# ScalarE scales all four tiles of a group in a row in the edge stage of a two-layer graph network

## The chip, the cores and the metric

One core of one Trainium2 chip runs the whole program. The metric is the device time of one execution in microseconds (us). All times below come from three timed runs of the kernel before and from one profiled execution of it.

## What is computed

The reference is a two-layer graph transformer on 1250 nodes with 512 features: per layer a message passing part over 41,250 edges, an attention part and a feed-forward part with experts. The change touches only the message passing of the first layer. Cut to that:

```python
edge_dst, edge_src = (edge_index[0], edge_index[1])
pd0 = p0[edge_dst]
ip1 = jnp.einsum('eum,eum->eu', p1[edge_dst], p1[edge_src]) / 3.0
s0 = jnp.concatenate([pd0, pd0, ip1], axis=-1)
...
w = ssp(edge_attr @ W_f1) @ W_f2 * (ssp(s0 @ W_s1) @ W_s2)
w1, w2, w3, w4 = jnp.split(w, 4, axis=-1)
x0e, x1e = split_irreps(x[edge_src])
sh0, sh1 = (edge_sh[:, 0], edge_sh[:, 1:4])
out0 = w1 * x0e * sh0[:, None] + w4 * (jnp.einsum('eum,em->eu', x1e, sh1) / jnp.sqrt(3.0))
...
```

The messages of all edges are then summed by node. `sh1` holds three numbers per edge; multiplying vectors of an edge by them is the scaling of the title.

## The kernel before

The program runs its stages one after another. The edge stage, `stage_edges`, stands between the mixer of layer one and the output of the message passing, and takes about 1.25 of the 3.03 ms. It sorts the edges into 90 groups of 512 (`GROUPS`), each held as four tiles `j` = 0 to 3 of 128 edges. All engines run the same loop over the groups `c`, each in an order written out by hand in its own `step`; only semaphores tie them.

For one group this is the way of the data, with the tiles' names as the trace prints them (with `edge_` before them):

- **SyncE** loads `rec` (line 795), 40 numbers per edge: features, ids, the three numbers of `sh1` in columns 33 to 35.
- **GpSimd** (POOL) turns the ids to integers (line 821), then issues four indirect gathers of destination rows into `at_d` (line 827, a ring of two groups), and four of source rows into `at_s` (line 835, a ring of three groups). Ahead of the source gathers of group g it waits for three things of group g - 3, whose place it overwrites: `scaled_set` (ScalarE has scaled all four tiles), `y_set` (VectorE has made its products from them) and `joined` (TensorE has used the join columns).
- **VectorE** multiplies source and destination vectors (`multiply`, line 1077), which waits for both gathers.
- **TensorE** turns that product (line 855), and multiplies it and the turned features with the first weights (lines 873, 875).
- **ScalarE** takes the softplus apart into magnitude, exponential and logarithm (lines 977, 981, 985), **VectorE** puts it together (`soften`, line 1081).
- **TensorE** makes the edge weights in two halves `h` (tiles h and h + 2) into the PSUM tiles `wa` and `wb` (lines 888, 892); **ScalarE** copies `wa` out (`keep_weights`, lines 992 and 993), and **VectorE** multiplies it with `wb` (`weigh`, line 1100).
- **VectorE** makes for each half the weighted scalar features (`vectors`, line 1105, semaphore `vec_set`), and **ScalarE** scales this and the three vector features of each tile by `sh1` into `scaled` (`scale`, three instructions of line 1006 for each tile, twelve for each group). `scale(j)` waits for the half j % 2 of `vec_set`.
- **VectorE** adds and weighs dot products from `scaled` (lines 1118, 1122, 1126), adds them to the message (line 1132), and **TensorE** sums messages and scaled vectors by node (`sum_up`, lines 918 and 919), behind the wait for `msg_set` of line 1132.
- Beside this TensorE counts pairs of nodes (`join`, lines 902 and 907), and ScalarE copies these counts out once per group (`keep_joins`, line 1013).

Group c's work is spread over neighbouring steps. On TensorE the step of c turns and prepares group c + 1, makes the second half of c's weights, sums group c - 1, and between the two parts of that sum makes the first half of the weights of c + 1. On ScalarE the step of c goes: scale tiles 1 and 3 of group c - 1; take c + 1's features; copy its turned product; copy the second weights of c; the softplus of c + 1; scale tiles 0 and 2 of c; copy c's joins; copy the first weights of c + 1. VectorE's step of c begins with the product of c + 1 (line 1077), then `weigh` of half 0 of c, which needs the first weights that ScalarE copied at the end of its step before.

Of the kernel before, what the change touches and what calls it, by code (L numbers as in the profile page):

```python
# [390 lines left out]
LAST = TILES - 1  # L391
# [319 lines left out]
def stage_edges(nc, k, w, table_d, table_s, records, acc, pairs, w_next):  # L711
# [9 lines left out]
    with ExitStack() as ctx:  # L721
# [42 lines left out]
        LAST = GROUPS - 1  # L764
# [24 lines left out]
        with nc.Block() as block:  # L789
# [160 lines left out]
            def _(act):  # L950
# [6 lines left out]
                def take_drivers(i, c):  # L957
                    places = drivers[:, :, :, :].rearrange("p t q f -> p q t f")
                    act.wait_ge(rec_in[c % RINGR], rec_turns(i, c) * 16)
                    act.activation(places[:, :, :, 0:32], rec[:, c % RINGR, :, 0:32].rearrange("p (q t) f -> p q t f", t=2),  # L960
                                   ACT.Copy)
                    act.wait_ge(d_in[c % RINGD], d_turns(i, c) * (16 * G))
                    act.activation(places[:, :, :, 32:64],
                                   at_d[:, c % RINGD, :, 384:416].rearrange("p (q t) f -> p q t f", t=2),
                                   ACT.Copy).then_inc(drivers_set, 1)

                def keep_inner(i, c):
                    act.wait_ge(inner_turned, i * BODY + (c + 1))
                    act.activation(innerT[:, :], turn[:, :], ACT.Copy).then_inc(inner_kept, 1)

                def keep_drivers(i, c):
                    act.wait_ge(drivers_turned, i * BODY + (c + 1))
                    act.activation(driversT[:, :], turn[:, 0:256], ACT.Copy).then_inc(drivers_kept, 1)

                def magnitude(i, c):
                    act.wait_ge(pre_filled, i * BODY + (c + 1))
                    act.activation(soft[:, :], turn[:, 256:512], ACT.Abs).then_inc(mag_set, 1)
# [9 lines left out]
                def keep_weights(i, c, h):  # L987
                    act.wait_ge(wa_filled, i * (BODY * 2) + (2 * c + h + 1))
                    act.wait_ge(ww_set, i * (BODY * 2) + (2 * c + h + 2))
                    for q in range(PAIRS):  # L990
                        j = 2 * q + h
                        act.activation(wa_sb[:, q, 0:256], wa[:, q, 0:256], ACT.Copy, scale=rec[:, c % RINGR, j, 32:33])  # L992
                    act.activation(wa_sb[:, :, 256:512], wa[:, :, 256:512], ACT.Copy).then_inc(wa_kept, 1)  # L993

                def spread_out(i, c):
                    act.wait_ge(one_set, i * BODY + (c + 1))
                    act.wait_ge(sums_filled, i * BODY + (c + 1))
                    act.activation(spread[:, c % 2, :, :], one_d[:, c % 2, :, :], ACT.Copy).then_inc(spread_set, 1)

                def scale(i, c, j, first=False):  # L1000
                    act.wait_ge(vec_set, i * (BODY * 2) + (2 * c + j % 2 + 1))
                    if j == 0 and not first:
                        act.wait_ge(sums_filled, i * BODY + (c + 1))
                    units = at_s[:, c % RINGS, j, 0:HOT].rearrange("p (n u) -> p n u", u=MUL)
                    for m in range(3):
                        done = act.activation(scaled[:, c % 2, j, m, :, :], units[:, 1 + m:5:3 - m, :], ACT.Copy,  # L1006
                                              scale=rec[:, c % RINGR, j, 33 + m:34 + m])
                    return done

                def keep_joins(i, c):  # L1010
                    act.wait_ge(joined, i * BODY + (c + 1 + RINGS))
                    act.wait_ge(pairs_added, i * BODY + (c + 1))
                    act.activation(joins_sb[:, :], joins[0:P, 0:HALVES], ACT.Copy).then_inc(joins_kept, 1)

                def step(i, c, first, last):
                    if not first:
                        scale(i, c - 1, 1)
                        scale(i, c - 1, 3).then_inc(scaled_set, 1)
                    if not last:
                        take_drivers(i, c + 1)  # L1020
                        keep_inner(i, c + 1)
                    keep_weights(i, c, 1)
                    if not last:
                        keep_drivers(i, c + 1)
                    spread_out(i, c)
                    if not last:
                        magnitude(i, c + 1)
                        exponential(i, c + 1)
                        logarithm(i, c + 1)
                    scale(i, c, 0, first)  # L1030
                    scale(i, c, 2)
                    keep_joins(i, c)
                    if not last:
                        keep_weights(i, c + 1, 0)

                take_drivers(0, 0)
                keep_inner(0, 0)
# [3 lines left out]
                logarithm(0, 0)  # L1041
                keep_weights(0, 0, 0)
                steps(act, step)
                scale(0, LAST, 1)
                scale(0, LAST, 3).then_inc(scaled_set, 1)

            @block.vector
            def _(dve):
# [1984 lines left out]
```

## Time and profile before

| what | us |
|---|---|
| median of 3 runs | 3033.36 |
| the runs | 3031.9, 3033.36, 3041.3 |
| the profiled execution | 3031.7 |
| its span in the trace | 3029.8 |
| stretch from the first steady step of the edge stage to its last product (line 1077) | 1205.0 |

The span is what the trace shows from its first to its last instruction; 1.9 us of the profiled execution lie outside it. In the rows further down an engine's "busy" is the time in which it executed something; the bracket at the end of a timeline row is the idle time just before it and who ended it. "issue" there means that the profile saw nothing that the engine waited for. Matmuls overlap each other, so that TensorE's busy share is not a measure of its peak.

### The profile page before, as it was taken

How to read it: one execution, taken by the hardware profiler on the slowest of the kernel's cores; microseconds unless marked ns; L12 is line 12 of the kernel's file. 1: busy time of each engine (PE TensorE's matmuls, PEld its weight loads, DVE VectorE, ACT ScalarE, POOL GpSimd, SP SyncE). 2: the span in 40 equal slices, each digit the busy share in tenths (PEclk: the TensorE clock that was granted, in tenths of full speed). 3: DMA queues.
4: the chain of work that ended last, by engine and by line, in shares of the span. 5: the costliest groups of instructions: out<-in, count | busy, mean ns of one | idle time of the engine just before them, and what ended most of it. 6: DMA issues, size and time to landing. Idle time of an engine off the chain costs nothing. (4 is left out here: it accounts for less than half of the span.)

```text
span 3029.8 us, 40106 instructions
## 1 busy us (share of the span) xinstructions
PE 2664.5 (88%) x12633; PEld 1393.2 (46%) x12633; DVE 1748.9 (58%) x2675; ACT 1404.8 (46%) x3277; POOL 1529.0 (50%) x1471
## 2 busy tenths in 40 slices
PE   1699996699999999999999987989998699999956
PEld 1543332344444444444444446733333346778633
DVE  7222234588888888888888874334443623034522
ACT  1112220577777878777777871113332201255310
POOL 4777775676676777667676630346774000000033
PEclk9899998799999999999999997999999799999968
DMA  4411102777777777777777745179896500000445
GB/s 132 134 51 34 34 22 64 241 248 235 253 239 242 247 241 250 236 248 244 239 252 235 243 146 165 32 279 336 319 323 216 141 0 1 1 1 2 139 155 165
DMA packets 195559, 513.99 MB, mean 170 GB/s; under 512 B 49905, under 2 KB 72845, under 8 KB 195453
## 3 DMA queue, kind: packets, MB, share of 16 engines
q0 software_dynamic: 116176, 334.46, 33.8%
q1 hardware_dynamic: 79277, 178.15, 17.2%
q8 instruction: 62, 1.02, 0.1%
q14 instruction: 44, 0.36, 0.0%
HBM read 544.06 MB, written 46.97 MB: 195 GB/s over the span
## 5 line engine op out<-in xcount | busy, mean ns | idle before, releaser
L827 POOL DMA_INDIRECT edge_at_d<-table_d,edge_ids x360 | 468.2, 1301 | 166.3 <-issue 91.8
L835 POOL DMA_INDIRECT edge_at_s<-table_s,edge_ids x360 | 372.5, 1035 | 215.2 <-ACT edge_scaled L1006 119.1
L1006 ACT ACTIVATE edge_scaled<-edge_at_s,edge_rec 128x256 f32<-128x256 f32 x1080 | 449.3, 501 | 0.0
L918 PE MATMUL edge_sums<-edge_msg,edge_spread 128*125 128x512 f32 x720 | 386.1, 618 | 16.2 <-DVE edge_msg L1132 7.6
L688 POOL DMA_INDIRECT records<-records_rec,records_slot x323 | 325.3, 1007 | 108.4 <-issue 95.1
L919 PE MATMUL edge_sums<-edge_scaled,edge_spread 128*125 128x384 f32 x720 | 292.9, 489 | 0.0
L2672 POOL MEMSET switch_none<- 16x128 f32 x1 | 0.2, 195 | 563.2 <-POOLq L1592 563.2
L1100 DVE TENSOR_TENSOR edge_ww<-edge_wb,edge_wa_sb 128x1024 f32<-128x1024 f32 x180 | 219.7, 1220 | 24.8 <-ACT edge_wa_sb L993 16.9
L919 PEld LDWEIGHTS edge_sums<-edge_scaled,edge_spread 128*125 128x125 f32 x720 | 136.2, 189 | 175.5 <-issue 175.5
L1077 DVE TENSOR_TENSOR edge_at_s<-edge_at_s,edge_at_d 128x1536 f32<-128x1536 f32 x90 | 158.4, 1760 | 92.9 <-DMA edge_at_s<-table_s,edge_ids 92.6
L888 PE MATMUL edge_wa<-edge_out_w,edge_hidden 32*128 32x512 f32 x720 | 205.3, 646 | 3.6 <-DVE edge_hidden L1081 3.6
L892 PE MATMUL edge_wb<-edge_out_w,edge_hidden 32*128 32x512 f32 x720 | 205.3, 646 | 0.0
L855 PE MATMUL edge_turn<-k_ident,edge_at_s 128*128 128x128 f32 x1080 | 139.7, 280 | 73.1 <-DVE edge_at_s L1077 72.5
L992 ACT ACTIVATE edge_wa_sb<-edge_wa,edge_rec 128x256 f32<-128x256 f32 x360 | 151.2, 471 | 102.3 <-PE edge_wa L888 102.3
L918 PEld LDWEIGHTS edge_sums<-edge_msg,edge_spread 128*125 128x125 f32 x720 | 121.4, 188 | 156.8 <-issue 108.6
L855 PEld LDWEIGHTS edge_turn<-k_ident,edge_at_s 128*128 128x128 f32 x1080 | 121.7, 144 | 120.7 <-DVE edge_at_s L1077 77.9
L1443 DVE TENSOR_SCALAR mix_probs<-mix_dots 125x417 f32<-125x417 f32 (+1 forms) x120 | 71.1, 593 | 153.4 <-PE mix_dots L1302 153.4
L1111 DVE TENSOR_TENSOR edge_msg<-edge_ww,edge_at_s 128x1536 f32<-128x1536 f32 x90 | 157.5, 1750 | 0.0
L907 PE MATMUL edge_joins<-edge_at_s,edge_one_d 128*125 128x512 bf16 x720 | 150.6, 312 | 0.0
L1396 ACT ACTIVATE mix_probs<-mix_dots 125x417 f32<-125x417 f32 (+1 forms) x120 | 62.3, 519 | 162.3 <-PE mix_dots L1302 162.3
L2165 DVE TENSOR_SCALAR experts_e<-experts_e 128x256 f32<-128x256 f32 x52 | 16.8, 324 | 183.3 <-ACT experts_e L2142 183.3
L1302 PE MATMUL mix_dots<-mix_qk 64*125 64x417 f32 (+1 forms) x480 | 115.9, 560 | 0.9 <-DVE mix_qk L1433 0.8
(422 smaller groups left out, 5135.5 us busy)
## 6 DMA issues: line engine op xcount, KB each, us to landing
experts_mat<-in_L_ffn_w_dram SPq DMA_DIRECT2D x54, 1024.0 KB, 9.0
ffn_mat<-in_L_ffn_w_dram SPq DMA_DIRECT2D x42, 1024.0 KB, 9.0
sw_switch<-in_L_ffn_expert_w_dram SPq DMA_DIRECT2D x16, 1024.0 KB, 9.8
edge_rec<-records SPq DMA_DIRECT2D x90, 80.0 KB
records_rec<-in_edges_dram POOLq DMA_DIRECT2D x9, 660.0 KB, 4.3
edge_at_d<-table_d,edge_ids POOLq DMA_INDIRECT x360
edge_at_s<-table_s,edge_ids POOLq DMA_INDIRECT x360
records<-records_rec,records_slot POOLq DMA_INDIRECT x323
```

What stands on the lines that cost most here:

```text
L688: pool.indirect_dma_start(out=self.records, out_offset=bass.IndirectOffsetOnAxis(ap=self.slot[:, n:n + 1], axis=0), in_=self.rec[:, b, f, ...
L827: pool.indirect_dma_start(out=at_d[:, rd, j, :], out_offset=None, in_=table_d, in_offset=bass.IndirectOffsetOnAxis(ap=ids[:, rr, j, 0:1], ...
L835: pool.indirect_dma_start(out=at_s[:, rs, j, :], out_offset=None, in_=table_s, in_offset=bass.IndirectOffsetOnAxis(ap=ids[:, rr, j, 1:2], ...
L855: done = pe.matmul(turn[:, j * 128:(j + 1) * 128], at_s[:, c % RINGS, j, 512 + m * MUL:512 + (m + 1) * MUL], k.ident[:, :], start=(m == 0) ...
L888: done = pe.matmul(wa[:, q, :], hidden[rows, c % 2, cols], out_w[rows, :], start=True, stop=True)
L892: done = pe.matmul(wb[:, q, :], hidden[rows, c % 2, cols], out_w[rows, :], start=True, stop=True)
L918: pe.matmul(sums[0:P, :], spread[:, c % 2, j, :], msg[:, c % 2, j, :], start=(j == 0), stop=False)
L919: done = pe.matmul(sums[0:P, MUL:D], spread[:, c % 2, j, :], scaled[:, c % 2, j, :, 1, :], start=False, stop=(j == G - 1))
L1006: done = act.activation(scaled[:, c % 2, j, m, :, :], units[:, 1 + m:5:3 - m, :], ACT.Copy, scale=rec[:, c % RINGR, j, 33 + m:34 + m])
L1077: dve.tensor_tensor(pair, pair, at_d[:, c % RINGD, :, 0:384], ALU.mult).then_inc(prod_set, 1)
L1100: dve.tensor_tensor(ww[:, c % 2, two, :], wb[:, :, :], wa_sb[:, :, :], ALU.mult).then_inc(ww_set, 1)
L1111: dve.tensor_tensor(msg[:, b, :, MUL:D].rearrange("p j (m u) -> p j m u", m=3), ww[:, b, :, MUL:2 * MUL].unsqueeze(2).to_broadcast([128, G ...
```

## The change

Each group's scaling is now done in one piece. On ScalarE, `scale` of tiles 1 and 3 is called right behind `scale` of tiles 0 and 2 in the same step, and no longer at the start of the next. The copy of the next group's first weights (`keep_weights(i, c + 1, 0)`) now follows the twelve scalings, and the copy of the joins comes last. The two calls behind the loop, for the last group, go. No instruction is added or left out, no size changes, and the code of the other engines stays as it is.

```diff
                 def step(i, c, first, last):
-                    if not first:
-                        scale(i, c - 1, 1)
-                        scale(i, c - 1, 3).then_inc(scaled_set, 1)
                     if not last:
                         take_drivers(i, c + 1)
                         keep_inner(i, c + 1)
...
                         logarithm(i, c + 1)
                     scale(i, c, 0, first)
                     scale(i, c, 2)
-                    keep_joins(i, c)
+                    scale(i, c, 1)
+                    scale(i, c, 3).then_inc(scaled_set, 1)
                     if not last:
                         keep_weights(i, c + 1, 0)
+                    keep_joins(i, c)
 
                 take_drivers(0, 0)
...
                 steps(act, step)
-                scale(0, LAST, 1)
-                scale(0, LAST, 3).then_inc(scaled_set, 1)
```

On ScalarE, from the logarithm of one step to the copy of the turned product in the next, inside the loop. Before:

```order
L985 ACTIVATE edge_soft<-edge_soft,k_half 128x256
L1006 ACTIVATE edge_scaled<-edge_at_s,edge_rec 128x256 x6
L1011 REGISTER_ALU
L1013 ACTIVATE edge_joins_sb<-edge_joins 125x625
L989 REGISTER_ALU
L992 ACTIVATE edge_wa_sb<-edge_wa,edge_rec 128x256 x2
L993 ACTIVATE edge_wa_sb<-edge_wa 128x2x256
L1006 ACTIVATE edge_scaled<-edge_at_s,edge_rec 128x256 x6
L960 ACTIVATE edge_drivers<-edge_rec 128x2x2x32
```

The same place of the changed kernel:

```order
L985 ACTIVATE edge_soft<-edge_soft,k_half 128x256
L1006 ACTIVATE edge_scaled<-edge_at_s,edge_rec 128x256 x12
L989 REGISTER_ALU
L992 ACTIVATE edge_wa_sb<-edge_wa,edge_rec 128x256 x2
L993 ACTIVATE edge_wa_sb<-edge_wa 128x2x256
L1011 REGISTER_ALU
L1013 ACTIVATE edge_joins_sb<-edge_joins 125x625
L960 ACTIVATE edge_drivers<-edge_rec 128x2x2x32
```

The second six scalings moved ahead of the weights' copy and the joins' copy, and those two changed places; what stands before the logarithm and behind the joins is as it was. VectorE, TensorE, GpSimd and SyncE have the same rows in the same order in both kernels.

## Rows read from the trace of the kernel before

**Rows 1.** The page: the span, and each engine's busy time.
```profile
span 3029.8 us, 40106 instructions
...
PE 2664.5 (88%) x12633; PEld 1393.2 (46%) x12633; DVE 1748.9 (58%) x2675; ACT 1404.8 (46%) x3277; POOL 1529.0 (50%) x1471
```

**Rows 2.** The edge stage as one stretch: engines, TensorE's clock, DMA share, GB/s.
```profile
582.60:1787.60 1205.00, 1125.86 (x5501) 554.75 (x5500) 1041.88 (x1290) 953.05 (x2319) 838.29 (x771) 1.00 0.74 243
```

**Rows 3.** The same stretch by lines: count, busy, mean ns, idle before, releasers.
```profile
L1077 DVE TENSOR_TENSOR edge_at_s<-edge_at_s,edge_at_d 128x1536 f32<-128x1536 f32 x86 | 151.4, 1760 | 75.5 <-DMA edge_at_s<-table_s,edge_ids 75.2
...
L827 POOL DMA_INDIRECT edge_at_d<-table_d,edge_ids x342 | 450.4, 1317 | 158.2 <-issue 87.9 <-POOL edge_ids L821 69.4 <-ACT edge_scaled L1006 0.9
L835 POOL DMA_INDIRECT edge_at_s<-table_s,edge_ids x344 | 354.2, 1030 | 202.6 <-ACT edge_scaled L1006 111.1 <-issue 91.6
```

**Rows 4.** The same stretch, waits: in total, times, longest.
```profile
PE edge_turn L855 <- DVE edge_at_s L1077: 31.6, 43, 1.6
```

**Rows 5.** Timeline of TensorE, one step: start, duration, what, idle before.
```profile
1219.08 0.65 PE L873 MATMUL edge_turn<-edge_driversT,edge_from_drivers 64*64 64x256 f32 x4 [0.43 <-ACT edge_driversT L973]
...
1220.83 1.09 PE L918 MATMUL edge_sums<-edge_msg,edge_spread 128*125 128x512 f32 x2
...
1228.18 1.47 PE L855 MATMUL edge_turn<-k_ident,edge_at_s 128*128 128x128 f32 x12
...
1232.59 0.65 PE L873 MATMUL edge_turn<-edge_driversT,edge_from_drivers 64*64 64x256 f32 x4 [0.42 <-ACT edge_driversT L973]
```

**Rows 6.** Timeline of ScalarE in that step.
```profile
1221.22 0.51 ACT L985 ACTIVATE edge_soft<-edge_soft,k_half 128x256 f32<-128x256 f32 x1
1221.64 2.49 ACT L1006 ACTIVATE edge_scaled<-edge_at_s,edge_rec 128x256 f32<-128x256 f32 x6
1224.03 0.67 ACT L1013 ACTIVATE edge_joins_sb<-edge_joins 125x625 int32<-125x625 f32 x1
1225.26 0.84 ACT L992 ACTIVATE edge_wa_sb<-edge_wa,edge_rec 128x256 f32<-128x256 f32 x2 [0.55 <-PE edge_wa L888]
1225.99 0.60 ACT L993 ACTIVATE edge_wa_sb<-edge_wa 128x512 f32<-128x512 f32 x1
1226.46 2.50 ACT L1006 ACTIVATE edge_scaled<-edge_at_s,edge_rec 128x256 f32<-128x256 f32 x6
1228.86 0.30 ACT L960 ACTIVATE edge_drivers<-edge_rec 128x128 f32<-128x128 f32 x1
```

**Rows 7.** Timeline of VectorE around it.
```profile
1220.00 0.68 DVE L1132 TENSOR_TENSOR edge_msg<-edge_msg,edge_last_part 128x512 f32<-128x512 f32 x1
...
1224.11 1.75 DVE L1111 TENSOR_TENSOR edge_msg<-edge_ww,edge_at_s 128x1536 f32<-128x1536 f32 x1
1226.29 1.76 DVE L1077 TENSOR_TENSOR edge_at_s<-edge_at_s,edge_at_d 128x1536 f32<-128x1536 f32 x1 [0.43 <-DMA edge_at_s<-table_s,edge_ids]
1227.97 1.22 DVE L1100 TENSOR_TENSOR edge_ww<-edge_wb,edge_wa_sb 128x1024 f32<-128x1024 f32 x1
...
1231.48 0.69 DVE L1126 TENSOR_TENSOR edge_last_part<-edge_ww,edge_dot 128x512 f32<-128x512 f32 x1
1232.37 1.22 DVE L1100 TENSOR_TENSOR edge_ww<-edge_wb,edge_wa_sb 128x1024 f32<-128x1024 f32 x1 [0.20 <-DVE edge_last_part L1126]
```

**Rows 8.** Timeline of GpSimd around it.
```profile
1215.42 0.94 POOL L835 DMA_INDIRECT edge_at_s<-table_s,edge_ids  x1 [1.83 <-ACT edge_scaled L1006]
...
1224.34 2.34 POOL L827 DMA_INDIRECT edge_at_d<-table_d,edge_ids  x1 [1.83 <-issue]
1226.99 1.88 POOL L827 DMA_INDIRECT edge_at_d<-table_d,edge_ids  x1 [0.30 <-issue]
...
1230.43 0.95 POOL L835 DMA_INDIRECT edge_at_s<-table_s,edge_ids  x1 [0.30 <-issue]
```

**Rows 9.** Timeline of GpSimd, an earlier stretch: first source gathers, four steps apart.
```profile
977.97 1.13 POOL L835 DMA_INDIRECT edge_at_s<-table_s,edge_ids  x1 [0.46 <-issue]
...
1033.62 0.98 POOL L835 DMA_INDIRECT edge_at_s<-table_s,edge_ids  x1 [0.61 <-issue]
```

## The prediction

> **What bounds the kernel now.** I read the page first. TensorE is busy for 88% of the span, all other engines for 46 to 58% [rows 1]. That average says little about one stage, so I then took the edge stage alone, the only one that the change touches: from the product of the fourth group (line 1077) to that of the last, 1205.0 us with TensorE's clock granted in full, 1.00, and the DMA engines at 0.74 [rows 2]. The stretch holds 86 of these products, one for each step [rows 3], so a step takes 1205.0 / 86 = 14.01 us on average.
>
> Next, the lines and the waits of that stretch. VectorE's product waits 75.2 us for source rows still on their way [rows 3]; TensorE, behind it, stands idle for 31.6 us in 43 of the 86 steps [rows 4]. GpSimd in turn holds the source gathers back for 111.1 us until ScalarE has scaled the group whose place they take [rows 3]. That is a loop: scaling complete, gathers, landing, product, TensorE's turn, softplus, scaling.
>
> Last, the timelines, to see how short a step can be. From 1219.08 to 1232.59, from one line 873 to the next, TensorE does a step in 13.51 us [rows 5]. It waits for no product in it. Of the 86 steps some 30 take 13.50 to 13.54 us like this one; they alternate with steps of 14.2 to 15.2 us. Only one near the end is below 13.5. So **13.51 us is TensorE's own pace**, and 14.01 - 13.51 = 0.50 us a step, 0.50 x 86 = 43 us in all, is what late source rows cost. That is more than the 31.6 us of its plain idle time, because a late product also stretches the 12 turns that follow it.
>
> **Part 1: the last six scalings come earlier.** In this step ScalarE finishes the logarithm at 1221.73, scales six from 1221.64 until the next instruction begins at 1224.03, so 2.39 us, copies joins, waits 0.55 us for the weights, copies these until 1226.59, and scales the other six from 1226.46 until 1228.96 [rows 6]. In the new order twelve follow each other: 1221.64 + 2.39 + 2.50 = 1226.53. The group's release comes 1228.96 - 1226.53 = 2.4 us earlier. Tiles 1 and 3 need VectorE's second `vectors`, which comes right behind its soften at the logarithm's end, some 1.5 us before the seventh scaling; I cost that wait at nothing.
>
> What is last then for the gathers? Of their other two conditions, the products of line 1111 end at 1224.11 + 1.75 = 1225.86 [rows 7], still 0.7 us before 1226.53, and the joins are long done. So scaling stays the last releaser, and the whole 2.4 us count, as long as GpSimd is free. When it did wait, the source gathers began at 1215.42 [rows 8], and the product that needed them began at 1226.29 after waiting for them [rows 7]: 10.87 us from first gather to product. The other waited cases of the stretch lie between 9.9 and 11.8 us. In the new order, a release at 1226.53 plus 0.8 us (what lies between a release and the gather now) gives a first gather at 1227.3 and rows there at 1227.3 + 10.87 = 1238.2. At TensorE's pace the products of line 1111 end at 1225.86 + 13.51 = 1239.37, and only then can line 1077 run. So 1.2 us of slack stand where 0.87 us of mean wait (75.2 / 86) stood; even the longest landing, 11.8 us, just fits. **Gain of this part: up to 0.50 us a step.**
>
> **Part 2: the first weights' copy comes later.** It began at 1225.26 and would now begin at 1226.44, where the twelfth scaling lets go; its 0.55 us of waiting is swallowed. It takes 1225.99 + 0.60 - 1225.26 = 1.33 us, so it ends at 1227.77 instead of 1226.59 [rows 6]. Who waits? VectorE's `weigh` (line 1100). Today the product of line 1077 covers it: `weigh` began at 1227.97, behind the product, though the copy had been done for 1.4 us [rows 7]. With rows in time, the product would run from 1225.86 and `weigh` could start at 1227.5; the copy allows it from about 1227.77 + 0.2 = 1227.97. That is the very time of today. The cover is therefore used up, with nothing over.
>
> Does 1227.97 hold TensorE at 13.51 us? From `weigh` at 1227.97 VectorE goes on without a gap until line 1126 ends at 1232.17, and its second `weigh` then waited 0.20 us for exactly that [rows 7]. In the step before, the message of line 1132 ended at 1220.68 [rows 7] and TensorE's sum began at 1220.83 [rows 5], 0.15 us behind it. So the message is what starts the sum, and the first `weigh` sits at the edge: each 0.1 us by which it starts later than 1227.97, 0.21 us before TensorE's turn at 1228.18 [rows 5], adds up to 0.1 us to each step. Bounds: nothing (the tie holds, as in this row) and 0.1 us (two instruction hand-overs in a row that I can't see in this order). I take 0.03 us, near the row itself: 0.03 x 86 = 3 us lost.
>
> **Part 3: joins last, calls behind the loop gone.** The joins' copy takes 0.67 us and ends near 1228.4 instead of 1224.7 [rows 6]. TensorE needs its place for the next group's joins only behind its turn and its second weights, over 2 us after 1228.18, and VectorE adds it later still: nothing. The features' copy behind it starts at 1228.3 instead of 1228.86 [rows 6], so ScalarE is no later for the turned product. At the ends of the stage stand two steps where no product covers the weights' copy, and where the first and last scalings come earlier: between -2.4 and +2.4 us in all, taken as 0. SyncE's record loads also hang on the release, six groups ahead; they only come earlier.
>
> **GpSimd and the port.** The gathers have a mean of 1.317 us for destination and 1.030 us for source rows, though the shortest take 0.94 [rows 3, 8]. The rows show why: one from 1224.34 ends at 1226.68, which is 0.82 us behind the end of line 1111 at 1225.86, and the next ends at 1228.87, again 0.82 us behind the end of line 1077 at 1228.05 [rows 7, 8]. A gather that meets a long VectorE instruction waits for its end. In the new order the source gathers begin near 1227.3, four of them and the conversion take some 5.9 us, and the destination gathers fall from 1233.2 to about 1238.5, while the long pair of lines 1111 and 1077 runs from 1237.6 to 1241.1. Mostly they miss it, at about 11.7 us for GpSimd's round against 13.51. The Trainium skill, page "SBUF — State Buffer", section "Who interferes with whom", says that a VectorE instruction with two SBUF inputs contends with a GpSimd one that reads SBUF, and that the second to issue blocks; the trace agrees, by those 0.82 us. The same section infers from a probe that such an instruction doesn't hold up descriptor generation; by that GpSimd's round would be fixed and the first rival below would have no chance, which the two rows speak against.
>
> **The rivals.**
>
> *GpSimd becomes the bound.* From 977.97 to 1033.62 it made four rounds in 55.65 us, 13.91 each, without one wait for ScalarE [rows 9]: there its destination gathers kept meeting the long pair, and its round was as slow as the loop. If the new phase falls back into that pattern, the step stays at 13.91: (14.01 - 13.91) x 86 = 9 us, 3025. If it does in half of the steps, 13.7 and 3007. Against it: in that pattern the source gathers start about 1.2 us after TensorE's turn, and I expect them 0.9 us before it, where the neighbouring rows have rounds of 11.3 to 12 us.
>
> *The late weights decide, and it is slower.* Place: `weigh` of half 0. Price: 8.6 us for each 0.1 us past the tie. It breaks even where `weigh` starts 0.50 us later than 1227.97 against TensorE's step. If the second `vectors` or the longer row of waits held the twelfth scaling back by 0.7 us, the step would be 14.21: 3033.4 + 17 = 3050. For it speaks that the cover is used up; against it, that every duration in the chain comes from rows of the same instructions.
>
> *It doesn't do what it says.* The gathers go on starting when they did, since something else releases them (GpSimd itself, `y_set`): 3033. Speaking for it are the rows where a gather started without a wait for ScalarE, as at 1230.43 [rows 8].
>
> **How the numbers follow.** 43 - 3 = 40 us. The profiled execution took 3031.7 us, and would take 2992; against the median of 3033.4 this is **2993 us**. I give this case 0.77, with a range of its own from 2984 (all 43 us and both ends well, and a little of the turns' time on top) to 3003 (0.15 us lost per step). GpSimd as the bound has 0.13, of which 0.09 lies between 3005 and 3024; no effect 0.04; late weights and slower 0.06. The range of 8 in 10 goes from 2984 to 3014, well into the half-way case of GpSimd. A measurement of this kernel can tell about 0.3%, 9 us, from no change. Faster by more than that: 0.77 + 0.09 = 0.86; within it: 0.04 + 0.04 = 0.08; slower: 0.06.
>
> **What would show it.** Right: 86 products in about 1164 us; line 1077's wait for the DMA from 75 us to under 15; TensorE's wait for it gone; a new wait of line 1100 for ScalarE's line 993, 0.3 to 0.5 us in nearly every step; GpSimd waiting for scaling in nearly every step; all steps alike, without the alternation. Wrong: line 1077 still waiting as long (landing, not start, was the limit); TensorE idle before line 918 (the tie was missed); destination gathers of 2 us everywhere (GpSimd's round).

## The result and the profile after

| | kernel before | changed kernel |
|---|---|---|
| median, us | 3033.64 (4 runs, 3031.9 to 3041.3) | 2989.47 (4 runs, 2988.96 to 2996.63) |
| ratio to before | | 0.9869, 95% interval 0.9849 to 0.9889 |
| profiled execution, us | 3031.7 | 2988.96 |
| span, us | 3029.8 | 2987.1 |

The changed kernel is faster by 1.3%, and 42.7 us shorter in span. In VectorE's part of the program its line numbers are 3 lower than before: the product is line 1074, `weigh` 1097, the long product of the messages 1108, the message's last sum 1129.

The page of the changed kernel, its span and engines, beside [rows 1]:

```profile
span 2987.1 us, 40092 instructions
...
PE 2656.3 (89%) x12633; PEld 1402.0 (47%) x12633; DVE 1744.7 (58%) x2675; ACT 1395.0 (47%) x3277; POOL 1420.9 (48%) x1471
```

TensorE's, VectorE's and ScalarE's busy times moved by 10 us or less. GpSimd's fell by 108 us, with the same count of instructions; this comes back below.

The same stretch as in [rows 2], from the fourth group's product to the last (length; busy time of TensorE, its weight loads, VectorE, ScalarE and GpSimd; granted clock, DMA share, GB/s):

```profile
577.60:1738.60 1161.00, 1114.76 (x5504) 560.15 (x5503) 1038.35 (x1291) 944.50 (x2322) 732.11 (x769) 1.00 0.76 252
```

1161.0 / 86 = 13.50 us a step, where it was 14.01. That is 44.0 us. The clock is 1.00 in both, so it has no part in it. The stretch by lines, which answers [rows 3]:

```profile
L827 POOL DMA_INDIRECT edge_at_d<-table_d,edge_ids x340 | 367.4, 1081 | 157.8 <-issue 69.5 <-POOL edge_ids L821 69.4 <-PE edge_joins L907 18.9
...
L835 POOL DMA_INDIRECT edge_at_s<-table_s,edge_ids x344 | 347.6, 1011 | 264.8 <-ACT edge_scaled L1006 181.0 <-issue 83.5 <-ACT edge_drivers L963 0.3
...
L1074 DVE TENSOR_TENSOR edge_at_s<-edge_at_s,edge_at_d 128x1536 f32<-128x1536 f32 x86 | 150.6, 1751 | 0.0
```

The last row is the plainest sign: VectorE's product waited 75.2 us for source rows, and now waits for nothing. (The number behind the last bar is the idle time before it.) GpSimd's wait for the scaling rose from 111.1 to 181.0 us, and it is now a regular 2.3 us in 78 of 86 steps instead of an alternation. The destination gathers fell from 1317 to 1081 ns each, since they now mostly miss VectorE's long pair of instructions (1108 and 1074).

The same stretch's waits, of which the first rows answer [rows 4]; TensorE's wait of 31.6 us for the product is no longer in the list:

```profile
POOL edge_at_s L835 <- ACT edge_scaled L1006: 181.0, 78, 2.5
...
DVE edge_ww L1097 <- ACT edge_wa_sb L993: 48.3, 154, 0.6
...
PE edge_sums L918 <- DVE edge_msg L1129: 0.4, 1, 0.4
```

`weigh` (line 1097) has the new wait: it waited 9.1 us in 22 places before and 48.3 us in 154 now. There are only 86 steps, so this row adds up two waits. The first `weigh` of a step waits in 85 steps, 32.5 us in all or 0.38 us each; this is the tie that the prediction spoke of. The second `weigh`, which needs ScalarE's copy of the second weights, waits in 69 steps for 15.8 us; all 22 waits of before were its. TensorE shows neither as a wait. The second one comes back below.

One step's timelines follow. It runs from TensorE's line 873 at 1219.19 to the next at 1232.69, 13.50 us; the step of [rows 5] began 0.11 us earlier by the clock, which is to be added when the two are compared. ScalarE, beside [rows 6]:

```profile
1221.33 0.51 ACT L985 ACTIVATE edge_soft<-edge_soft,k_half 128x256 f32<-128x256 f32 x1
1221.75 4.89 ACT L1006 ACTIVATE edge_scaled<-edge_at_s,edge_rec 128x256 f32<-128x256 f32 x12
1226.54 0.81 ACT L992 ACTIVATE edge_wa_sb<-edge_wa,edge_rec 128x256 f32<-128x256 f32 x2
1227.26 0.58 ACT L993 ACTIVATE edge_wa_sb<-edge_wa 128x512 f32<-128x512 f32 x1
1227.73 0.68 ACT L1013 ACTIVATE edge_joins_sb<-edge_joins 125x625 int32<-125x625 f32 x1
1228.30 0.31 ACT L960 ACTIVATE edge_drivers<-edge_rec 128x128 f32<-128x128 f32 x1
```

The twelve scalings end at 1226.64. Less the 0.11 us, that is the predicted 1226.53, so the second `vectors` held nothing up. VectorE and TensorE, beside [rows 7] and [rows 5]:

```profile
1220.11 0.68 DVE L1129 TENSOR_TENSOR edge_msg<-edge_msg,edge_last_part 128x512 f32<-128x512 f32 x1
...
1224.24 1.75 DVE L1108 TENSOR_TENSOR edge_msg<-edge_ww,edge_at_s 128x1536 f32<-128x1536 f32 x1
1225.90 1.75 DVE L1074 TENSOR_TENSOR edge_at_s<-edge_at_s,edge_at_d 128x1536 f32<-128x1536 f32 x1
1227.96 1.22 DVE L1097 TENSOR_TENSOR edge_ww<-edge_wb,edge_wa_sb 128x1024 f32<-128x1024 f32 x1 [0.30 <-ACT edge_wa_sb L993]
```

```profile
1219.19 0.65 PE L873 MATMUL edge_turn<-edge_driversT,edge_from_drivers 64*64 64x256 f32 x4 [0.43 <-ACT edge_driversT L973]
...
1220.35 0.48 PE L907 MATMUL edge_joins<-edge_at_s,edge_one_d 128*125 128x512 bf16 x2
1220.94 1.10 PE L918 MATMUL edge_sums<-edge_msg,edge_spread 128*125 128x512 f32 x2
...
1228.29 1.47 PE L855 MATMUL edge_turn<-k_ident,edge_at_s 128*128 128x128 f32 x12
...
1232.69 0.65 PE L873 MATMUL edge_turn<-edge_driversT,edge_from_drivers 64*64 64x256 f32 x4 [0.43 <-ACT edge_driversT L973]
```

The product now follows line 1108 at once. The message of line 1129 ends at 1220.79, and TensorE's sum (line 918) starts at 1220.94, 0.15 us behind it, as in the kernel before. GpSimd, beside [rows 8]:

```profile
1213.95 1.00 POOL L835 DMA_INDIRECT edge_at_s<-table_s,edge_ids  x1 [2.33 <-ACT edge_scaled L1006]
...
1223.77 1.37 POOL L827 DMA_INDIRECT edge_at_d<-table_d,edge_ids  x1 [0.30 <-issue]
1227.45 1.03 POOL L835 DMA_INDIRECT edge_at_s<-table_s,edge_ids  x1 [2.31 <-ACT edge_scaled L1006]
```

The first source gather starts 0.81 us behind the last scaling (predicted 0.8). Its round is 13.50 us less 2.31 of waiting, 11.2 us.

**Where the 42.7 us are.** The 86 steps gave 43.9 us. From the stage's first product to its fourth it took 39.17 us instead of 42.35 (-3.2), and from the last product to the next stage's first matmul 47.22 instead of 49.84 (-2.6). The stage began 1.8 us earlier, so the next one began 51.6 us earlier. Of this, 8.9 us are lost again over the stages behind, in which not a line has changed. In a second traced execution of the same kernel (e1_again) the next stage began 46.6 us earlier and 2.4 us were lost; that span was 44.2 us below the one before. So how the gain divides between the stages differs between executions of one kernel; what is behind the 8.9 us of this one was not traced further.

### The profile page after: what moved, and what is told of

It reads as the page before. It is cut to its first block and busy times, and to the rows that moved or that the text cites. A ratio compares the mean times of both kernels' runs of the same rounds, so it can differ in the third digit from the quotient of the medians.

```text
span 2987.1 us, 40092 instructions
## 1 busy us (share of the span) xinstructions
PE 2656.3 (89%) x12633; PEld 1402.0 (47%) x12633; DVE 1744.7 (58%) x2675; ACT 1395.0 (47%) x3277; POOL 1420.9 (48%) x1471
## 3 DMA queue, kind: packets, MB, share of 16 engines
q8 instruction: 62, 1.02, 0.1%
## 5 line engine op out<-in xcount | busy, mean ns | idle before, releaser
L835 POOL DMA_INDIRECT edge_at_s<-table_s,edge_ids x360 | 364.0, 1011 | 274.1 <-ACT edge_scaled L1006 185.7
L827 POOL DMA_INDIRECT edge_at_d<-table_d,edge_ids x360 | 387.4, 1076 | 166.6 <-issue 74.1
L1006 ACT ACTIVATE edge_scaled<-edge_at_s,edge_rec 128x256 f32<-128x256 f32 x1080 | 440.1, 494 | 0.0
```

Source lines behind the costliest of these rows:

```text
L827: pool.indirect_dma_start(out=at_d[:, rd, j, :], out_offset=None, in_=table_d, in_offset=bass.IndirectOffsetOnAxis(ap=ids[:, rr, j, 0:1], ...
L835: pool.indirect_dma_start(out=at_s[:, rs, j, :], out_offset=None, in_=table_s, in_offset=bass.IndirectOffsetOnAxis(ap=ids[:, rr, j, 1:2], ...
```

## The experiments

Kernels of one batch ran on the same chip and are compared with the kernel before on that chip. Step lengths are means over TensorE's first line 873 of each steady step, from the trace of each; a spread is their standard deviation.

### Batch 1: is it the release, and how much of it is needed?

The kernel before took 3032.3 us here (median of 13 runs).

**e1_again**, the changed kernel once more.

> The changed kernel once more, for a second trace of the stages behind the edge stage. In the first trace the edge stage (first product to the next stage's first matmul) was 49.7 us shorter than before, yet the span only 42.7 us: from the next stage on 9.4 us came back. If that is chance of the execution, the later stages here stand nearer to those of the kernel before, and the time lies within 2980 to 2997. If the change brings it on, the same 9 us show again in the same stages, and the time is 2989 again. Steps of 13.50 us either way.

2991.08 us, ratio 0.9864, interval 0.9847 to 0.9880; step 13.503 us with a spread of 0.01. The result repeats.

**e2_joins_between**: the early release is kept, but the joins' copy stands ahead of the weights' copy, which so comes 0.6 us later.

```diff
                     scale(i, c, 3).then_inc(scaled_set, 1)
+                    keep_joins(i, c)
                     if not last:
                         keep_weights(i, c + 1, 0)
-                    keep_joins(i, c)
```

> Twelve scalings in a row as in the changed kernel, but the joins' copy (0.68 us) ahead of the weights' copy. Release and gathers stay as after the change; the first weigh comes 0.57 us later. Theory of the tie, as the prediction put it (each 0.1 us late costs up to 0.1 us per step): steps of 14.0 to 14.1 us, 3033 to 3040. Theory of the tie over two steps: weigh, dots, second weigh, message and sum stretch from one step into the next and decide only over two, so half the delay counts: 13.75 to 13.8, near 3013. Rival, VectorE has slack: 2989.

3016.45 us, ratio 0.9938 (0.9919 to 0.9957); step 13.784 us. Sixty per cent of the gain is gone, by one copy of 0.68 us in the wrong place. VectorE's timeline and TensorE's, one step of e2:

```profile
1219.46 1.23 DVE L1097 TENSOR_TENSOR edge_ww<-edge_wb,edge_wa_sb 128x1024 f32<-128x1024 f32 x1 [0.97 <-ACT edge_wa_sb L993]
```

```profile
1210.04 0.65 PE L873 MATMUL edge_turn<-edge_driversT,edge_from_drivers 64*64 64x256 f32 x4 [0.45 <-ACT edge_driversT L973]
```

`weigh` starts 9.42 us behind line 873, where it was 8.77 us (1227.96 - 1219.19) in the changed kernel: 0.65 us later. The step grew by 0.28 us, not quite half of that. By the order of the instructions, the chain from `weigh` runs through the dots and the second `weigh` to the message and TensorE's sum, that is from one step into the next, and comes back to the weights' copy two steps on. A delay in it is then shared by two steps. The joins' copy keeps ScalarE for 0.57 us (1228.30 - 1227.73 in the changed kernel's row), and half of that is the 0.28 us measured. That the time fits is shown; the chain itself is read from the program.

**e3_late_release**: the changed kernel, but the source gathers also wait until ScalarE has taken up the next group's features, which stands some 2 us behind the twelfth scaling, about where the release was before.

```diff
                     pool.wait_ge(joined, i * BODY + (c + 1))
+                    pool.wait_ge(drivers_set, i * BODY + (c + 2))
```

> ScalarE's order as in the changed kernel, but GpSimd's source gathers also wait until ScalarE has taken the next group's features (line 963), which comes about where the release stood before the change. Theory of the release: product waits for source rows come back (60 to 80 us), steps alternate again, 3022 to 3036. Rival, the gain comes from ScalarE's order itself (a swallowed wait, joins out of the way) or from another phase of VectorE: 2989 to 2995.

3028.12 us (10 runs), ratio 0.9984 (0.9966 to 1.0001); step 13.93 us. Nearly all of the gain is gone, with everything else of the change in place. Its waits in the stretch 620 to 1720:

```profile
POOL edge_at_s L836 <- ACT edge_drivers L964: 79.9, 42, 2.9
...
DVE edge_at_s L1075 <- DMA edge_at_s<-table_s,edge_ids: 60.2, 66, 2.4
```

The wait for source rows is back, and with it the alternation of steps (13.93 with a spread of 0.50). This is the experiment that makes the cause shown and not argued.

**e4_nine_ahead**: nine scalings, the weights' copy, then the last three scalings. Weights come 1.2 us earlier, the release 1.3 us later than in the changed kernel.

```diff
                     scale(i, c, 1)
-                    scale(i, c, 3).then_inc(scaled_set, 1)
                     if not last:
                         keep_weights(i, c + 1, 0)
+                    scale(i, c, 3).then_inc(scaled_set, 1)
```

> Nine of the twelve scalings (tiles 0, 2, 1) ahead of the weights' copy, tile 3 behind it, joins last. The release comes 1.2 us earlier than before the change instead of 2.4, the weights' copy where it was before the change. Theory: rows arrive just in time for TensorE's 13.50 us, steps of 13.50 to 13.65, 2989 to 3002. If the late weights, not TensorE, hold the changed kernel's step at 13.50, this one is faster than it, 2975 to 2985. If the gain goes with the release in proportion, half of it: 3010.

2999.82 us, ratio 0.9893 (0.9876 to 0.9909); step 13.55 us with a spread of 0.22. Its waits, 620 to 1720:

```profile
POOL edge_at_s L835 <- ACT edge_scaled L1006: 127.2, 68, 1.9
...
DVE edge_at_s L1074 <- DMA edge_at_s<-table_s,edge_ids: 11.6, 25, 2.0
```

Half of the earlier release already brings most of the gain. Source rows are late in 25 steps still. Earlier weights give nothing back: the undisturbed steps stay at 13.50 us. The reason stands in one step of this run, on VectorE, ScalarE and TensorE:

```profile
1218.08 1.21 DVE L1097 TENSOR_TENSOR edge_ww<-edge_wb,edge_wa_sb 128x1024 f32<-128x1024 f32 x1
...
1222.93 1.23 DVE L1097 TENSOR_TENSOR edge_ww<-edge_wb,edge_wa_sb 128x1024 f32<-128x1024 f32 x1 [0.65 <-ACT edge_wa_sb L993]
1224.07 0.68 DVE L1129 TENSOR_TENSOR edge_msg<-edge_msg,edge_last_part 128x512 f32<-128x512 f32 x1
```

```profile
1222.13 0.60 ACT L993 ACTIVATE edge_wa_sb<-edge_wa 128x512 f32<-128x512 f32 x1
```

```profile
1224.90 1.09 PE L918 MATMUL edge_sums<-edge_msg,edge_spread 128*125 128x512 f32 x2
```

The first `weigh` no longer waits, but the second one does: it stands idle for 0.65 us until 0.20 us behind the end of ScalarE's copy of the second weights (1222.73). The message then ends at 1224.75, and TensorE's sum starts 0.15 us later. TensorE makes the second weights right behind its turn, so this is a chain that TensorE closes with itself in every step: sum, turn, second weights, their copy, second `weigh`, message, sum. The same 0.20 us stand between that copy and the second `weigh` in 85 of the 86 steps of the changed kernel and in 76 of the 86 of the kernel before. In e2 this wait is gone, because there the late first `weigh` came last.

### Batch 2: what holds the step at 13.50?

The kernel before took 3029.6 us here (6 runs).

**e5_joins_last**: the kernel before with the joins' copy alone moved, behind the weights' copy. The scalings stay apart.

```diff
                     scale(i, c, 2)
-                    keep_joins(i, c)
                     if not last:
                         keep_weights(i, c + 1, 0)
+                    keep_joins(i, c)
```

> The kernel before, with only the joins' copy moved behind the next weights' copy; scalings as before. ScalarE then waits longer for the weights, which TensorE fills no sooner, so the second scalings and the release stay where they were. Theory: 3033, within 5 us. Rival, the 0.68 us of the joins on ScalarE's way matter: 3010 to 3020.

3055.14 us, ratio 1.0089 (1.0061 to 1.0117): slower, which the expectation missed. Its waits, 620 to 1720:

```profile
POOL edge_at_s L835 <- ACT edge_scaled L1006: 149.7, 71, 3.6
...
ACT edge_wa_sb L992 <- PE edge_wa L888: 129.2, 155, 1.4
...
DVE edge_at_s L1077 <- DMA edge_at_s<-table_s,edge_ids: 85.0, 71, 2.1
```

In the old order the joins' copy filled the time in which ScalarE has to wait for the weights anyway, and its place was free. Moved, it leaves that gap empty (ScalarE's wait for line 888) and stands ahead of the second six scalings, so that the release comes 0.6 us later (7.8 us behind the logarithm's end, 7.2 before). The step is 14.22 us. With the three other cases that makes a row: release 2.4 us earlier, 13.50 us a step; about 1.2 us earlier, 13.55; unchanged, 14.01; 0.6 us later, 14.22. While rows are late, the step follows the release at somewhat over a third of it (0.46 us for 1.2, 0.21 for 0.6); once they are in time it doesn't. A third is what the ring of three groups suggests, since the gathers of group g wait for the scaling of group g - 3 and the loop so closes over three steps; no run changed the length of the ring.

**e6_dots_first**: the changed kernel, with VectorE's last addition to the message (line 1129) ahead of its second `weigh`, which takes 1.22 us.

```diff
-                    weigh(i, c, 1, c < 2)
                     if not first:
                         add_dots(i, c - 1)
+                    weigh(i, c, 1, c < 2)
```

> The changed kernel, and VectorE adds the dots (line 1129) ahead of its second weigh instead of behind it. The message is then ready 1.3 us earlier than TensorE's sum can begin. Theory: the sum begins right behind the joins, 0.1 us earlier, steps of 13.4, 2980. Rival, nothing held by the message: 2989. Other side: the second weigh is 0.4 us later and holds TensorE's next weights: above 3000.

2959.44 us, ratio 0.9772 (0.9747 to 0.9797), a larger gain than was expected. The step is 13.24 us. One step of e6, TensorE and VectorE:

```profile
1221.70 0.48 PE L907 MATMUL edge_joins<-edge_at_s,edge_one_d 128*125 128x512 bf16 x2
1222.02 1.08 PE L918 MATMUL edge_sums<-edge_msg,edge_spread 128*125 128x512 f32 x2
```

```profile
1220.62 0.69 DVE L1129 TENSOR_TENSOR edge_msg<-edge_msg,edge_last_part 128x512 f32<-128x512 f32 x1
```

The sum of line 918 starts 0.32 us behind the last two joins of line 907; in the changed kernel it was 0.59 us (1220.94 - 1220.35). The message is done at 1221.31, 0.7 us ahead of it. So in the changed kernel, and in the fastest steps of the kernel before, **TensorE did wait for the message**, 0.27 us in each step. The trace hid that wait. TensorE's weight loads just ahead of the sum, first in the changed kernel, then in e6:

```profile
1220.91 0.29 PEld L918 LDWEIGHTS edge_sums<-edge_msg,edge_spread 128*125 128x125 f32 x2 [0.37 <-issue]
```

```profile
1221.97 0.30 PEld L918 LDWEIGHTS edge_sums<-edge_msg,edge_spread 128*125 128x125 f32 x2
```

An idle time of 0.37 us, put down to "issue", is gone once the message comes early. The edit takes the second `weigh`, and with it the wait for the second weights' copy, out of the message's way: e6 opens the chain that e4 showed.

**e8_joins_pair** asks the same from the other side: the changed kernel, with TensorE's joins of tile 3 moved from just ahead of that sum to before the hidden products. If the message is the limit, nothing may be gained, and the wait must come into view.

```diff
-                    join(i, c, (2,))
+                    join(i, c, (2, 3))
                     if not last:
                         hidden_products(i, c + 1)
-                    join(i, c, (3,))
```

> The changed kernel with only TensorE's joins of tile 3 moved ahead of the softplus' products. Theory: the sum behind them begins 0.15 us behind the message of line 1129, which does not move, so nothing is gained: 2989. Rival, the joins' place itself is what the step hangs on: 2952.

2986.05 us, ratio 0.9864 (0.9835 to 0.9893); the step stays at 13.503 us. TensorE's timeline and the waits of 620 to 1720:

```profile
1209.86 1.09 PE L918 MATMUL edge_sums<-edge_msg,edge_spread 128*125 128x512 f32 x2 [0.52 <-DVE edge_msg L1128]
```

```profile
PE edge_sums L918 <- DVE edge_msg L1128: 42.1, 81, 0.5
```

TensorE did that work earlier and then stood idle for the message, 0.52 us in each of 81 steps. That the message bound the changed kernel is shown twice.

**e7_dots_joins** does both, e6 and e8.

> As the run with the dots first, and TensorE makes the joins of tile 3 ahead of the softplus' products, where it stands idle 0.43 us for the copied features. Theory (TensorE's own row of work is the bound): that idle time is filled, steps of 13.05 to 13.15 us, 2950 to 2960. Rival: another engine's chain is as long, and little over 2980 is left of it.

2976.69 us, ratio 0.9831 (0.9802 to 0.9861): slower than e6 alone by 17 us, where a gain was expected. The step is 13.33 us with a spread of 0.23. GpSimd's timeline shows what came instead:

```profile
1228.73 1.96 POOL L827 DMA_INDIRECT edge_at_d<-table_d,edge_ids  x1 [0.30 <-issue]
...
1231.00 2.34 POOL L827 DMA_INDIRECT edge_at_d<-table_d,edge_ids  x1 [0.30 <-issue]
1233.64 0.95 POOL L835 DMA_INDIRECT edge_at_s<-table_s,edge_ids  x1 [0.30 <-issue]
```

The destination gathers meet VectorE's long instructions again, 1342 ns each in the mean instead of 1081, GpSimd doesn't wait for the scaling at 1233.64, and source rows are late once more. It is the rival "GpSimd becomes the bound", which the change itself avoided and the next step down ran into, though in part of the steps only: most still take 13.20 us.

### Batch 3: long instructions cut in two

The kernel before took 3031.11 us here (16 runs). "Cut" means that VectorE's two long instructions, the product of sources and destinations and the long product of the messages, each run as two of two tiles:

```diff
-                    dve.tensor_tensor(pair, pair, at_d[:, c % RINGD, :, 0:384], ALU.mult).then_inc(prod_set, 1)
+                    for a in (0, 2):
+                        done = dve.tensor_tensor(pair[:, a:a + 2, :], pair[:, a:a + 2, :],
+                                                 at_d[:, c % RINGD, a:a + 2, 0:384], ALU.mult)
+                    done.then_inc(prod_set, 1)
```

and the same for the long product.

**e9_dots_joins_split**: e7, cut.

> As the run with dots first and joins of tile 3 early (steps of 13.33 us, GpSimd never waiting for ScalarE, destination gathers of 1.34 us on average), and VectorE's two long instructions (lines 1077 and 1111 of the kernel before, 1.75 us each) are each cut into two of two tiles. Theory of the held-up gathers: none of 1.96 or 2.34 us is left, the mean falls to about 1.1 us, GpSimd's round to some 12.3 us, and the step to 13.05 to 13.15 us where TensorE or VectorE is the bound: 2950 to 2962. Rival, the gathers are slow for another reason (the DMA queues): same round, 2977, or slower by the two added instructions.

2963.91 us, ratio 0.9782 (0.9766 to 0.9798); e7's ratio was 0.9831. One of its lines, 620 to 1700:

```profile
L827 POOL DMA_INDIRECT edge_at_d<-table_d,edge_ids x327 | 358.8, 1097 | 152.3 <-issue 85.3 <-POOL edge_ids L821 67.0
```

From 1342 to 1097 ns: the cut does free the gathers, and GpSimd waits for the scaling again. But the step is 13.21 us, no shorter than e6's, where 13.05 to 13.15 had been expected. TensorE's weight loads say why (timeline of one step, and waits of 620 to 1700):

```profile
1215.63 1.29 PEld L855 LDWEIGHTS edge_turn<-k_ident,edge_at_s 128*128 128x128 f32 x12 [0.56 <-DVE edge_at_s L1074]
```

```profile
PEld edge_turn L855 <- DVE edge_at_s L1074: 45.9, 82, 0.6
```

The turn waits for VectorE's product, and not for rows. In e6, e9 and e11 (below) alike, the turn's first weight load starts 0.05 us behind the product's end in every step of the stretch, where in the changed kernel it starts 0.3 us behind. I read it as a second loop: softplus, `soften`, `vectors`, the long product, the product, TensorE's turn and its products for the next softplus. That these form the loop is argued from the order of the instructions; no run took it apart.

**e11_dots_split**: e6, cut.

> The run with the dots first (steps of 13.24 us), with the two long instructions cut. Theory: GpSimd then waits for ScalarE in most steps, its gathers fall to 1.1 us, and the step stays at TensorE's 13.21: within 5 us of that run, 2955 to 2962. If GpSimd's round was its bound: 2945 to 2952.

2959.11 us, ratio 0.9770 (0.9753 to 0.9786), and 13.214 us a step: the same as e6. Shorter gathers (1.09 us against 1.28) are worth nothing there, so GpSimd in e6 was close to the bound but not the bound. Its first source gather still started 0.81 us behind the last scaling in 73 of 81 steps, but mostly after only 0.65 us of idle time, where 0.30 us lie between any two gathers: some 0.35 us were left to it.

**e10_before_split**: the kernel before, cut.

> The kernel before, with only those two instructions cut in two each. In half of its steps GpSimd waited for ScalarE, in the others its own round of 13 to 14 us set the source gathers. Theory: the slow rounds shorten, but the release stays where it is (1.6 us behind TensorE's turn with the 0.8 us to the gather), so all steps come near 14.2 to 14.3 us, which is the release's loop: no gain, 3028 to 3045. Rival, the slow rounds were the cause of the lost 0.5 us: 2995 to 3015.

3031.14 us (10 runs), ratio 1.0001 (0.9987 to 1.0016): no gain, as expected, though the step is 13.95 us and not the 14.2 to 14.3 that the expectation had from the release's loop. Its lines, 620 to 1700:

```profile
L827 POOL DMA_INDIRECT edge_at_d<-table_d,edge_ids x311 | 352.8, 1135 | 143.3 <-issue 80.4 <-POOL edge_ids L821 62.9
L835 POOL DMA_INDIRECT edge_at_s<-table_s,edge_ids x309 | 314.1, 1016 | 237.5 <-ACT edge_scaled L1006 165.7 <-issue 71.8
```

Here the gathers are nearly as short as after the change (1.14 and 1.02 us against 1.08 and 1.01), and GpSimd waits for the scaling about as long in each step (165.7 us in some 78 steps, against 181.0 in 86), but the time is that of before. So shorter gathers alone bring nothing. e6 and e11 say the same of the early release: with it, 1.28 us and 1.09 us a gather give the same time. The changed kernel's shorter gathers are a side effect and not the source of its 43 us. In e7, where they take 1.34 us, rows come late again.

**e12_before_dots**: the kernel before with e6's edit.

> The kernel before, with only the dots ahead of the second weigh, which took 30 us off the changed kernel. Theory: here the source rows bind, so TensorE only waits longer for the product: 3025 to 3033. Rival, the two gains add up independently: 3003.

3022.25 us (7 runs), ratio 0.9968 (0.9955 to 0.9980); step 13.90. A little more than nothing: 9 us, which puts it just below the 3025 to 3033 expected. A row of its waits, 620 to 1720:

```profile
DVE edge_at_s L1077 <- DMA edge_at_s<-table_s,edge_ids: 64.3, 69, 2.3
```

The message's edit is worth 0.26 us a step behind the change and 0.1 us before it, since late rows still held most steps. Its fastest steps take 13.22 us, where those of the kernel before took 13.50: the message held those too. The gains are not additive but in series: the first bound has to go for the second to show.

## Why the prediction was right, and where its working was not

The forecast was 2993 us with a range of 2984 to 3014; 2989.47 us came out. By its own steps:

- **The loop over the release was the bound**: right, and shown by e3 (the release put back, the gain gone) and e5 (the release still later, slower than before). The release came exactly at 1226.53 by the old clock, the gather 0.81 us behind it, and the rows never late. The term of 43 us measured 43.9. One reading below it is slightly off: of the 77 waited cases the longest lies at 12.1 us from first gather to product and not at 11.8, which the slack of 1.2 us would just not have held.
- **"13.51 us is TensorE's own pace"**: wrong, with a harmless outcome. The step length was right because the fastest steps of the kernel before were already held by the same second bound, VectorE's message, and this bound stayed. But e6 ran at 13.24 us. The failing inference was "it waits for no product in it": no product delayed its turn, true, but it waited for the message, and the bracket said nothing of it. The same text, in Part 2, read the message as "what starts the sum" from 0.15 us between its end and the sum's start. The two sentences contradict each other, and I kept the wrong one for the floor. What sets the message was misread too: Part 2 has the second `weigh` waiting for line 1126 and so for the first `weigh`. In that step ScalarE's copy of the second weights ended at the same 1232.17, as this row of the kernel before shows, and over the stretch it is this copy that the second `weigh` follows (0.20 us behind it in 76 of 86 steps).

```profile
1231.57 0.60 ACT L993 ACTIVATE edge_wa_sb<-edge_wa 128x512 f32<-128x512 f32 x1
```

Had this been drawn through, the next 30 us could have been seen in advance.

- **The tie of the weights' copy**: the place and the moment were right (`weigh` at 1227.96, the first `weigh` waits in 85 of 86 steps, 0.38 us each). The price of missing it was mis-sized: "up to 0.1 us" for each 0.1 us measured 0.04 (e2: 0.28 us of step for 0.65 us of delay), which fits a chain that runs over two steps. In the other direction the price is nothing at all: in e4 the weights came 1.2 us earlier and the second weights' copy held the message in its place. The 3 us that I took off were not there; `weigh` came 0.12 us earlier against TensorE's step than in the row of before, not later.
- **Joins last cost nothing** behind twelve scalings in a row: right in the changed kernel, and e2 shows that the place ahead of the weights would have cost 25 us of the gain. That the same move is harmful in the old order (e5) was in no step of the prediction, and the expectation for e5 overlooked it too.
- **The ends of the stage**: taken as 0 with 2.4 us either way, they gave 3.2 and 2.6 us, so this term was too small by about 6 us in this execution. In e1_again, the same kernel, the first was 0.7 us (41.66 instead of 42.35) and the second 2.5, so only the second can be counted on. The last `weigh`, which no product covers, did wait longer, as the row below shows in place of 1.03 us before, but the last scalings were no longer waited for and that was worth more.

```profile
1754.46 1.22 DVE L1097 TENSOR_TENSOR edge_ww<-edge_wb,edge_wa_sb 128x1024 f32<-128x1024 f32 x1 [2.26 <-ACT edge_wa_sb L993]
```

- **GpSimd and the port**: the round was forecast at about 11.7 us and is 11.2. By the trace the mechanism stands: in e7 gathers of 1.96 and 2.34 us are back, and in e9 the mean of the destination gathers is 1.10 us once the VectorE instructions are half as long. The Trainium skill, page "SBUF — State Buffer", section "Who interferes with whom", infers from a probe that such a VectorE instruction doesn't hold up descriptor generation; these two runs differ in the length of those instructions alone, and show that indirect gathers are held up by them. Whether it is the making of their descriptors or the reading of their ids from SBUF that is held up, no run here separates, so the prediction's "speak against" goes further than its rows.
- **The rivals.** GpSimd as the bound did not occur (78 of 86 steps wait for the scaling), but e7 is close to that case. Late weights did not decide; e2, where they came later still, shows that they can. "It doesn't do what it says" fell with the first row on line 1074.
- **From the stage to the whole**: the sum had the stage's gain carried through in full. 8.9 us of it were lost behind the stage in this traced execution and 2.4 us in e1_again; together with the ends this brought the total back near the forecast. So the nearness of 2989 to 2993 is in part luck: errors of opposite sign.

## What to carry to other kernels

Follow a late arrival back to its release and count the microseconds between the release and the first consumer, in steps that have to wait and in those that don't: it is the place of one semaphore in one engine's program, and not any engine's speed, that was worth 43 us here. When a step's fastest instances look like an engine's own pace, look at what ends within 0.2 us ahead of each of its blocks before calling it so, and test it by bringing that producer forward. A copy has no place of its own that is good: the joins' copy was free in the gap of the old order, free at the end of the new one, and cost 25 us in the third place.

## What the runs showed of the hardware

- GpSimd's indirect gather takes 0.93 us at the least in these traces. Where it meets a VectorE product of two SBUF operands it ends about 0.82 us behind that instruction's end (0.81 to 0.83 for the long products before and after the change); the longest took 2.47 us before and 2.48 us in e7. Cutting 1.75 us instructions in halves brought the mean from 1.34 to 1.10 us (e7 to e9) and from 1.32 to 1.14 us (before to e10). The cut costs little: two halves of the product take 1.82 us, as the row below of e9 shows, where one took 1.75.

```profile
1213.76 1.82 DVE L1074 TENSOR_TENSOR edge_at_s<-edge_at_s,edge_at_d 128x768 f32<-128x768 f32 x2
```

- A wait of TensorE for a semaphore can stand in the trace as "issue" ahead of the weight load, and not as a wait of the matmul: 0.37 us ahead of line 918, of which 0.27 us were a wait for VectorE's message. When TensorE came 0.52 us too early, the same wait was named.
